# Five source layouts in HBM for the broadcast operand of a three-layer cross network

### Which function is being tuned?

```python
h = x
for i, (W, b) in enumerate(zip(Ws, bs)):
    L = W.shape[-1]
    Fk = h.shape[1]
    Wr = W.reshape(F0, Fk, L)
    z = jnp.einsum('bfd,bgd->bfgd', x, h)
    cur = jax.nn.relu(jnp.einsum('bfgd,fgl->bld', z, Wr) + b[None, :, None])
    if i != n - 1:
        h = cur[:, :L // 2]
        direct = cur[:, L // 2:]
    else:
        direct = cur
    outs.append(direct)
return jnp.concatenate(outs, axis=1).sum(-1)
```

### What was edited?

Block data for x_bc comes from five sources. Group 0 is read from the input itself, with rows of 2 KB each. Group 1 is read from one copy of each half. Groups 2, 3 and 4 are read from eight copies of each half in HBM, whose pitches are 40 KB, 40 KB + 1280 B and 44 KB + 256 B; 16 source addresses then serve 128 partitions, in a single transfer with one increment of the semaphore instead of two transfers with one each. The layouts of a block are written by 11 transfers instead of 5.

```diff
@@ -35,7 +35,9 @@
 NGROUP = T1 // GROUP
 NA = 3
 PAIR_ROWS = 59
-LAYOUT_DMAS = 5
+LAYOUT_DMAS = 11
+
+COPIES = {1: (1, 2048), 2: (8, 10240), 3: (8, 10240 + 320), 4: (8, 10240 + 1024 + 64)}
 LAYOUT_AHEAD = 4
@@ -184,7 +186,8 @@
 
 
 
-        x_halves = nc.dram_tensor("x_halves", (NBLK, 2, T1, NCOL), fp32, kind="Internal").ap()
+        x_groups = {g: nc.dram_tensor(f"x_group{g}", (NBLK, 2 * n, pitch), fp32, kind="Internal").ap()
+                    for g, (n, pitch) in COPIES.items()}
 
         w0_rows = nc.dram_tensor("w0_rows", (2, F, KS * T0, L), fp32, kind="Internal").ap()
         x_pairs = nc.dram_tensor("x_pairs", (NBLK, PAIR_ROWS, NCOL), fp32, kind="Internal").ap()
@@ -260,24 +263,39 @@
         def lay_out(queue, b, par):
 
             cols = x_t[:, bass.ds(b * NCOL, NCOL)]
-            for to, rows in ((x_halves[bass.ds(b, 1), 0, :, :], cols[0:F:2, :]),
-                             (x_halves[bass.ds(b, 1), 1, 0:T1 - 1, :], cols[1:F:2, :]),
-                             (x_halves[bass.ds(b, 1), 1, T1 - 1:T1, :], cols[F - 1:F, :]),
-                             (x_pairs[bass.ds(b, 1), 0:F, :], cols),
-                             (x_pairs[bass.ds(b, 1), F:PAIR_ROWS, :], cols[0:PAIR_ROWS - F, :])):
-                queue.dma_start(to[0], rows).then_inc(laid_out[par], 16)
+            for g, (n, pitch) in COPIES.items():
+                for half in range(2):
+                    rows = cols[2 * GROUP * g + half:min(2 * GROUP * (g + 1), F):2, :].unsqueeze(0)
+                    t = rows.shape[1]
+                    to = x_groups[g][bass.ds(b, 1), n * half:n * (half + 1), 0:GROUP * NCOL][0].rearrange("c (t n) -> c t n", n=NCOL)
+                    queue.dma_start(to[:, 0:t, :], rows.to_broadcast([n, t, NCOL])).then_inc(laid_out[par], 16)
+                    if t < GROUP:
+                        queue.dma_start(to[:, t, :], cols[F - 1:F, :].to_broadcast([n, NCOL])).then_inc(laid_out[par], 16)
+            queue.dma_start(x_pairs[bass.ds(b, 1), 0:F, :][0], cols).then_inc(laid_out[par], 16)
+            queue.dma_start(x_pairs[bass.ds(b, 1), F:PAIR_ROWS, :][0], cols[0:PAIR_ROWS - F, :]).then_inc(laid_out[par], 16)
 
         def layouts(half):
             return 16 * LAYOUT_DMAS * (half + 1)
 
-        def load_x(queue, b, par, g, halves=(0, 1)):
-            for half in halves:
-                rows = x_halves[bass.ds(b, 1), half, GROUP * g:GROUP * (g + 1), :]
-                queue.dma_start(x_bc[64 * half:64 * half + 64, par, GROUP * g:GROUP * (g + 1), :],
-                                rows.to_broadcast([64, GROUP, NCOL])).then_inc(x_loaded[g][par], 16)
-
-        def x_count(half):
-            return 32 * (half + 1)
+        def load_x(queue, b, par, g):
+            to = x_bc[:, par, GROUP * g:GROUP * (g + 1), :].rearrange("p t n -> p (t n)")
+            if g in COPIES and COPIES[g][0] > 1:
+                n = 2 * COPIES[g][0]
+                rows = x_groups[g][bass.ds(b, 1), :, 0:GROUP * NCOL][0]
+                queue.dma_start(to, rows.unsqueeze(1).to_broadcast([n, 128 // n, GROUP * NCOL])).then_inc(x_loaded[g][par], 16)
+                return
+            for half in range(2):
+                if g in COPIES:
+                    rows = x_groups[g][bass.ds(b, 1), half, 0:GROUP * NCOL]
+                    queue.dma_start(to[64 * half:64 * half + 64, :], rows.to_broadcast([64, GROUP * NCOL])
+                                    ).then_inc(x_loaded[g][par], 16)
+                else:
+                    rows = x_t[2 * GROUP * g + half:2 * GROUP * (g + 1):2, bass.ds(b * NCOL, NCOL)]
+                    queue.dma_start(x_bc[64 * half:64 * half + 64, par, GROUP * g:GROUP * (g + 1), :],
+                                    rows.unsqueeze(0).to_broadcast([64, GROUP, NCOL])).then_inc(x_loaded[g][par], 16)
+
+        def x_count(g, half):
+            return (16 if COPIES.get(g, (1,))[0] > 1 else 32) * (half + 1)
 
         def load_x_pairs(queue, b):
             rows = x_pairs[bass.ds(b, 1), :, :]
@@ -580,7 +598,7 @@
                         dve.wait_ge(h1_ready, 2 * (b + 1))
                     for g in range(NGROUP):
                         if any(t // GROUP == g for t in tiles) and not any(t // GROUP == g for t in range(tiles[0])):
-                            dve.wait_ge(x_loaded[g][par], x_count(p.half))
+                            dve.wait_ge(x_loaded[g][par], x_count(g, p.half))
                     h = h1
                 else:
                     if s.tiles[0] == 0:
```

### Where does the old version spend its time?

How to read it: one execution, slowest core, us unless ns; L and a number is a source line. 1 busy time by engine, 2 the same in 40 slices (tenths; PEclk the granted TensorE clock), 3 DMA queues, 4 the chain that set the end, 5 groups by cost and what they waited for, 6 DMA issues and landing times.

```text
span 2519.9 us, 34423 instructions
## 1 busy us (share of the span) xinstructions
PE 2280.7 (91%) x8256; PEld 1536.7 (61%) x8256; DVE 2020.1 (80%) x1222; ACT 1479.6 (59%) x1670; POOL 2127.8 (84%) x900
## 2 busy tenths in 40 slices
PE   2899999999999999999999999999999999999998
PEld 1566666666666666666666666666666666666665
DVE  3687888888878878878888888788788788888886
ACT  2556656656556566566566565565665665665655
POOL 1688888888888888888888888888888888888888
PEclk9999999999999999999999999999999999999999
DMA  8998888887887888887888888878878888888780
GB/s 196 224 209 202 187 201 192 190 199 188 190 203 184 189 195 191 192 206 180 202 193 188 204 179 194 203 187 188 204 179 195 200 186 200 189 193 198 188 181 17
DMA packets 100919, 477.84 MB, mean 190 GB/s; under 512 B 35288, under 2 KB 37822, under 8 KB 52456
## 3 DMA queue, kind: packets, MB, share of 16 engines
q1 hardware_dynamic: 98496, 475.99, 81.3%
q10 hardware_dynamic: 2408, 1.68, 0.2%
HBM read 475.50 MB, written 15.91 MB: 195 GB/s over the span
## 4 chain that ended last, share of the span: by engine, by line
DVE 36%; PE 19%; issue 18%; ACT 16%; POOL 10%; DVEq 1%; DMA 1%; ACTq 0%; POOLq 0%
DVE z L591 26%; ACT z_h L473 12%; POOL z_l L601 10%; PE acc L380 8%; DVE z_l L601 6%; PE acc L387 6%; PE acc L401 5%; DVE z_psum L591 3%; ACT h L478 3%; DMA x_bc<-w_rows 1%; ACT direct L482 0%; DVEq L565 0%; ACTq L471 0%; DVEq L595 0%; ACTq L534 0%
## 5 line engine op out<-in xcount | busy, mean ns | idle before, releaser
L601 POOL TENSOR_TENSOR z_l<-z,z_h 128x1024 fp32r<-128x1024 f32 (+1 forms) x896 | 2127.6, 2401 | 387.7 <-ACT z_h L473 379.9
L591 DVE TENSOR_TENSOR z<-x_bc,h 128x2048 f32<-128x2048 f32 x576 | 1308.6, 2281 | 332.0 <-PE acc L401 181.9
L473 ACT ACTIVATE z_h<-z 128x1024 fp32r<-128x1024 f32 (+1 forms) x896 | 920.7, 1055 | 895.9 <-DVE z L591 894.3
L387 PE MATMUL acc<-z_h,w_h 128*128 128x512 f32 (+1 forms) x2240 | 901.6, 403 | 234.5 <-ACT z_h L473 231.7
L387 PE MATMUL acc<-z_h,w_l 128*128 128x512 f32 (+1 forms) x2240 | 887.6, 396 | 0.0
L401 PE MATMUL acc<-z_l,w_h 128*128 128x512 f32 (+1 forms) x2240 | 840.1, 454 | 1.3 <-POOL z_l L601 1.3
L380 PE MATMUL acc<-z,w_f 128*128 128x512 f32 (+1 forms) x1536 | 722.1, 592 | 0.0
L387 PEld LDWEIGHTS acc<-z_h,w_h 128*128 128x128 f32 (+1 forms) x2240 | 422.0, 188 | 387.0 <-ACT z_h L473 253.5
L401 PEld LDWEIGHTS acc<-z_l,w_h 128*128 128x128 f32 (+1 forms) x2240 | 412.3, 189 | 277.8 <-POOL z_l L601 115.7
L387 PEld LDWEIGHTS acc<-z_h,w_l 128*128 128x128 f32 (+1 forms) x2240 | 422.5, 189 | 95.8
L380 PEld LDWEIGHTS acc<-z,w_f 128*128 128x128 f32 (+1 forms) x1536 | 290.5, 189 | 218.9 <-issue 184.5
(11 more groups left out here) (13 smaller groups left out, 52.1 us busy)
## 6 DMA issues: line engine op xcount, KB each, us to landing
x_bc<-x_halves SPq DMA_DIRECT2D x640, 512.0 KB, 12.8
x_g<-x_pairs SPq DMA_DIRECT2D x64, 1638.0 KB
x_f<-x_pairs SPq DMA_DIRECT2D x64, 234.0 KB
x_pairs<-in_x_t SPq DMA_DIRECT2D x64, 78.0 KB
x_halves<-in_x_t SPq DMA_DIRECT2D x64, 40.0 KB
x_pairs<-in_x_t SPq DMA_DIRECT2D x64, 40.0 KB
x_halves<-in_x_t SPq DMA_DIRECT2D x64, 38.0 KB
out_y<-y_sum SPq DMA_DIRECT2D x128, 16.0 KB, 13.5
```

The lines of the kernel that those rows point to most:

```text
L387: m = nc.tensor.matmul(a[:, :], part[s.layer][0:k, w, :], z_h[0:k, slot, j, :], start=t == 0 and part is w_h, stop=False)
L473: nc.scalar.activation(z_h[0:r, slot, 0:n, :], z_of(s)[0:r, 0:n, :], ACT.Copy).then_inc(zh_made, 1)
L591: nc.vector.tensor_tensor(out, in0, in1, ALU.mult).then_inc(z_made, len(mine))
L601: engine.tensor_tensor(z_l[0:r, lo, 0:n, :], z_of(s)[0:r, 0:n, :], z_h[0:r, hi, 0:n, :], ALU.subtract).then_inc(done, 1)
```

### How long did it take before?

| what | value |
|---|---|
| time, median of 2 runs | 2523.81 us (2522.59 to 2525.02) |
| the profiled execution, its time | 2521.68 us |
| the profiled execution, its span | 2519.9 us |
| PE busy | 2280.7 us (91%) |
| POOL busy | 2127.8 us (84%) |
| DVE busy | 2020.1 us (80%) |
| ACT busy | 1479.6 us (59%) |
| DMA | 477.84 MB, mean 190 GB/s |

### Faster or slower?

New time over old: 1.0255, so slower.

The changed kernel took 2586.57 us (median of 2 runs, 2580.99 to 2592.16) against 2523.81 us before: ratio 1.0255, 95% interval 1.0213 to 1.0298. It is slower by 2.6%. The profiled execution had a span of 2579.2 us.

A forecast was written before the change was run, and what follows sets the result against it. The prediction took DVE's products, waiting on PE and POOL, to bound the kernel, with the added DMA work fitting into spare time. Only the start cost counted: 2524 + 6 = 2530 us, range 2516 to 2556.

The forecast's parts named there:

- No engine is waiting for the transfers the change rearranges: Steady stretch: DVE waited for an x_bc load only twice, 0.9 and 0.8 us; products waited on PE and POOL instead.
- The queue has room, the DMA engines leave 7 us of a block: Steady blocks: DMA engines 81.3% busy, about 7 us of 39 us free, so they should keep up, with little to spare.
- The queue has room: Issuing queue, steady blocks: it spends over 1380 us waiting for DVE's products, 21 us of each of 64 blocks.
- the 4 us I had estimated: DMA time per block: 4 us for the smaller pieces and the copies, less whatever the spread addresses give back.
- some 3 us more per block: Issuing queue: eleven layout issues instead of five, seven loads instead of ten, so 3 more issues, about 3 us per block.
- 12 more issues before the first loads, 6 us: Kernel start: 22 layout issues instead of ten delay x_f and x_g some 9.5 us, of which 6 us count.
- perhaps 10: Kernel start: the larger delay allowed for beside the 6 us counted, perhaps 10 us.
- Group 0 in 2 KB pieces: Group 0 loads: 2 KB pieces instead of 8 KB, costed together with the copies at 4 us of DMA time per block.
- What the spread addresses give back: Loads of groups 2 to 4: reading 16 addresses instead of 2 might return some of the 4 us; no size given.
- The strongest rival that was named: Every block: copies and 2 KB pieces cost 8 us or more, engines saturate, blocks grow 1 us or more, over 2590 us; chance 0.10.

### Why was the prediction wrong?

The forecast was 2530 us, 2516 to 2556; measured were 2586.57 us.

**Main cause.** The start of the changed kernel leaves the DMA queue backed up, and while it is backed up the transfers take so long that it never drained in the 64 blocks; x_g (the operand of layer 0, whose load the change leaves alone) then lands late in block after block. The number that shows it: with every transfer of the change kept and one pause of 32.5 us before block 2, to let the queue run empty, the kernel took 2567.39 us, all of its excess lying in the start and in the pause, and its packets took 33.4 us per engine and block instead of 37.3 us (blocks 20 to 59). Of the 59.3 us that the span grew by, 10.1 us are at the start and 49.0 us in blocks longer than 38.36 us; the pause removed those 49 and cost 32.

**"No engine is waiting for the transfers the change rearranges".** Right for before. After, DVE waited 111.2 us for x_g, in 56 of the blocks. Part of it replaces a wait that was there: the wait of DVE z_l for ACT z_h went from 112.7 to 34.5 us. The rest, 33 us, lengthens blocks. A further part of the 49 us goes with TensorE's clock: between the first block and the last ones it was at the lower of its two levels, 1.2 GHz, for ten stretches of 3.4 us, all in blocks of 39.9 us or more, and not once in the kernel before (granted clock 0.99 from 1000 to 2500 us, against 1.00 before and 1.00 with the pause); shortly before three of them, at 298.6, 1152.0 and 1428.4 us, TensorE had stood still for 1.8 us. At half the clock these stretches cost at most 17 us, an estimate.

**"The queue has room, the DMA engines leave 7 us of a block": the step that failed.** It took packet time as a fixed amount of work, to which a cost can be added. Packet time depends on what runs beside the packet. In the trace before, in one block, 32 x_g packets that started in 2 us in which no other kind did took 617 ns in the mean, and 24 that started within 2 us some 4 us later, beside 8 KB packets of x_bc, took 1148 ns. Over blocks 2 to 59 of that trace the 2397 x_g packets with no 8 KB packet beside them (on average over their time fewer than 0.3) took 662 ns, the 2930 with about three (2.7 to 3.5) 927 ns, and the 436 with eight or more 1175 ns. Before, no packet at all is in flight for 8.7% of the time in blocks 20 to 59, and a good part of x_g moves without x_bc; backed up, there is no such time: 14 KB packets took 823 ns before and 1175 ns after in blocks 20 to 59. Company is not the whole of it: with 3.5 to 5 of the 8 KB packets beside it, an x_g packet took 991 ns before and 1242 ns after, and why is open. So there are two conditions. Drained, the changed kernel needs 33.4 us of packet time per block, 1.7 more than before and less than the 4 us I had estimated. Backed up, it needs 37.3 us, and its blocks are 39.4 us long. The kernel before started backed up too, at 35 to 38 us, and got out within three blocks.

**"The queue has room", by its wait of over 1380 us for DVE.** That room is no fixed amount either. While the kernel is backed up, some issues of SyncE take long: in blocks 20 to 59 of the changed kernel three issues per block took more than 2 us, up to 14.2 us, and issuing took 30.5 us of a block. With the pause, the same issues took 15.3 us, and 11.2 us before the change. So the forecast of some 3 us more per block holds roughly for the drained queue (4.1 us), and the backed-up queue has no time left to catch up in. What is slow to move is then also late to be issued, which would keep a backlog going; this is argued from the two numbers and not shown.

**What decides whether it drains.** Two parts of the change together. Every kernel here began backed up, and two stayed so, the changed one and the one that also has group 0 in 8 KB pieces. Writing the copies and not reading them took 2537.63 us; reading them and not rewriting them took 2523.81 us; both together, even with group 0 in 8 KB pieces, 2581.9 us. With the writes kept and the reads taken back to one copy of each half, in two transfers instead of one, it was 2535.61 us. The cleanest pair, whose loads are all 8 KB, is the kernel that only writes the copies and the changed one with group 0 in 8 KB: in blocks 2 to 5, both backed up, their 8 KB packets took 591 and 646 ns, which for 640 packets a block over 16 engines is 55 x 640 / 16 = 2.2 us per block. A part of this needs no writes and no backlog: with group 0 in 2 KB pieces on both sides and the queue drained, reads from 16 addresses took 598 ns against 580 from 2 without the writes, and 601 against 586 with them. That the reads' being of freshly written data adds the rest is not shown, nor is whether it is the number of addresses or the single transfer that makes them longer.

**Why 37 us of packet time already fills a 39 us block.** The mean over 16 engines hides unequal shares. In the kernel before, exactly 13 x_g packets are in flight for half of the time in which any is. The landing records of x_g are 14 per load, where a load of x_bc has 16: the first comes 1.3 us after the issue, before any data, the others from 9.3 us on (18.5 us in the changed kernel). By the Trainium skill, "DMA: Bandwidth & Descriptors", section "Why a DMA increments its semaphore by 16 and not by 1", a transfer from this kind of queue runs on the largest number of engines up to 16 that divides the slowest dimension of both sides, those with the lowest numbers, and the issuing sequencer supplies the missing increments at once. For x_g, whose sides begin with 39 and 117, that gives 13 engines and one early record for the missing three, and the trace agrees. The copies are written by transfers whose slowest dimension is 8: by the same rule that is eight engines, and adding those seven transfers added 56 four-byte completion packets per block ((21,465 - 17,881) / 64), eight per transfer, while reading groups 2 to 4 in six transfers instead of three added 48, 16 per transfer. So the copies load eight engines with twice the mean. An estimate for the changed kernel in blocks 20 to 59, with x_g on 13 engines: its 117 packets of 1175 ns are 10.6 us on each of the 13, and what is left of 16 x 37.3 us, spread over 16, is 28.7 us, together 39.3 us of a block of 39.4 us. That the fullest engines set the pace, the landings of x_g show: in blocks 20 to 59 of the changed kernel twelve engines had landed it 20.8 us after its issue, in the mean, and the thirteenth at 31.0 us; with the pause these are 12.2 and 13.0 us. It is a single engine that is 10 us behind, and not eight. Which it is, and why one, the trace doesn't show, since its records carry no engine number; writes spread over 16 engines were not tried.

**"12 more issues before the first loads, 6 us".** The issues came nearly as forecast: x_g went out at 17.81 instead of 9.64 us. But its first use moved by only 1.0 us (28.00 to 29.02), since DVE had waited for the weights of layer 0 (24.9 us) until then. The start still cost 10.1 us, mostly later in the first block, in waits for x_bc (8.6 us, 1.7 before) and for the second x_g (3.9 us). The size is within the "perhaps 10" of the forecast and 4 us over its term, the place is wrong; that the start decides the condition of all later blocks was not in the forecast.

**Group 0 in 2 KB pieces.** Forecast as part of 4 us per block; alone it took 2523.55 us, ratio 1.0005, with 14 us more packet time per engine in the whole run. **What the spread addresses give back**: nothing. With the copies only read, an 8 KB packet took 599 ns in the whole run, 594 before, and 578 where group 0 alone was read in 2 KB pieces, so it rather became longer.

**The other side.** The strongest rival that was named, 8 us or more of added DMA time per block and blocks longer by 1 us or more, came near in size (0.8 us per block, 49.0 / 62) but not by its reason: the added transfers, with the queue drained, cost 1.7 us and fit, and backed up they and the longer packets of all kinds cost 5.6 us. Its chance of 0.10 rested on the same sum of fixed packet times.

### What carries over to other kernels?

A DMA share of 81% in the steady stretch doesn't say how much more fits: look at packet times of one transfer with the queue drained and backed up, and at how many blocks the kernel takes to work off the backlog of its start. A prefetching kernel near that limit can have two conditions that last, as this one did, and a change may shift it from one to the other though its added bytes would fit; letting the queue run empty once after the start is a cheap test of which it is. A queue whose single issues take several microseconds is a sign of the backed-up one. Count landing increments per transfer as well: they told here how few engines a transfer ran on, and the last of them, 10 us after the others, told that one engine was behind.

### What did the runs show that was not expected?

- The same packets and bytes of the changed kernel filled 92.3% or 84.2% of the engines' time, depending on whether DVE waited once, from 146 us on, for the loads issued by then. The x_g packets took 1175 or 825 ns (blocks 20 to 59).
- Taking 32.5 us of standing still into the kernel made it 19 us faster.
- 2 KB pieces read 64 times from the input cost almost nothing against 8 KB pieces: 14 us of packet time per engine in 2524 us.
- One engine of the 13 that move x_g finished 10 us after the other twelve while the queue was backed up (31.0 against 20.8 us after the issue), and less than 1 us after them once it was drained.
- The 8 KB packets of x_bc took 580 ns where 128 partitions were served from 2 addresses and 598 ns from 16, both with group 0 in 2 KB pieces. The Trainium skill, "DMA: Bandwidth & Descriptors", section "Latency and other measured facts", reports that copies between HBM tensors slow down with row pitches of large powers of two, from 207 GB/s at 512 KiB to 103 GB/s at 4 MiB, and that 4 KiB of padding on the 4 MiB pitch restored the rate. No run here has such a pitch (its copies are 40 KB to 44 KB and 256 B apart, the rows of the input 128 KiB), so none bears it out or contradicts it.
